# Centring and second norm of the second token half on ACT in place of DVE

## The diff under test

In the second half of the tokens (n = 1) the centring of the output projection and the second norm are ACT activations (Identity with a bias, and for the norm a scale, of one value per token). DVE makes the biases: the negated mean, and the negated mean times 1/sqrt. `centre_second` stands on ACT after the Silu of block 4, `norm_second` after that of block 7. The first half stays as it was.

```diff
 BY = dict(spread=4, weightsT0=7, divide=1, project=2, norms=2, ...
-          output=20, rstd3=22)
+          output=20, rstd3=22, centre=4, norm_second=7)
...
+        shift = sb("shift", [P, 2, HT])
...
             def norms(n):
                 at, src = blocks(n), tokens(Y[:, HN:])
                 dve.wait_ge(s_wo, n + 1)
                 yield from statistics(1, src, at)
-                yield from residual(1, x1, normed, src, x_in, at, n + 1)
+                if n == 0:
+                    yield from residual(1, x1, normed, src, x_in, at, n + 1)
+                    yield from statistics(2, x1[:, at, :], at)
+                    yield
+                    yield
+                    apply(2, normed, x1[:, at, :], at, n + 1).then_inc(s_xn2, 1)
+                    return
+                V.tensor_scalar(shift[:, 0, :], stats[1][:, 0, at], -1.0, None, ALU.mult).then_inc(s_mean, 1)
+                yield
+                yield
+                dve.wait_ge(s_centred, 1)
+                dve.wait_ge(s_rstd[1], 2)
+                for t in range(HT):
+                    col = at.start + t
+                    last = V.scalar_tensor_tensor(x1[:, col, :], normed[:, t, :], stats[1][:, 3, col:col + 1],
+                                                  x_in[:, col, :], ALU.mult, ALU.add)
+                yield from then(last)
                 yield from statistics(2, x1[:, at, :], at)
                 yield
-                yield
-                apply(2, normed, x1[:, at, :], at, n + 1).then_inc(s_xn2, 1)
+                dve.wait_ge(s_rstd[2], 2)
+                V.scalar_tensor_tensor(shift[:, 1, :], stats[2][:, 0, at], -1.0, stats[2][:, 3, at], ALU.mult,
+                                       ALU.mult).then_inc(s_shift, 1)
...
+            def centre_second():
+                act.wait_ge(s_mean, 1)
+                for t in range(HT):
+                    last = A.activation(normed[:, t, :], Y[:, HN + t * P:HN + (t + 1) * P], ACT.Identity,
+                                        bias=shift[:, 0, t:t + 1])
+                last.then_inc(s_centred, 1)
+            def norm_second():
+                act.wait_ge(s_shift, 1)
+                for t in range(HT):
+                    last = A.activation(normed[:, t, :], x1[:, HT + t, :], ACT.Identity, bias=shift[:, 1, t:t + 1],
+                                        scale=stats[2][:, 3, HT + t:HT + t + 1])
+                last.then_inc(s_xn2, 1)
...
                 if m == BY["weightsT"]:
                     weightsT(1)
+                if m == BY["centre"]:
+                    centre_second()
+                if m == BY["norm_second"]:
+                    norm_second()
```

More of the change, by code:

```diff
@@ L317, in program @@
         s_xn2 = sem("second_normed")
+        s_mean = sem("projection_mean_negated")
+        s_centred = sem("projection_centred")
+        s_shift = sem("second_shift")
         s_tp2 = sem("second_normedT_in_psum")
```

## The computation

```python
x = x + layernorm(attention(layernorm(x)))      # 16 heads of 8, relative positions
x = x + layernorm(moe(layernorm(x)))            # the "second norm" is the inner one here

def layernorm(x):                                # no scale or bias, eps 1e-5
    return (x - mean(x)) / sqrt(var(x) + eps)

def moe(x):                                      # x: tokens x 128
    scores = softmax(x @ gw + gb)                # 32 experts in 8 groups
    # best 4 groups by the sum of their top two, then the best 4 experts in them
    y = sum over experts e of weight[e] * ((silu(x @ w1[e] + b1[e]) * (x @ w3[e] + b3[e])) @ w2[e] + b2[e])
    return y + (silu(x @ sw1 + sb1) * (x @ sw3 + sb3)) @ sw2 + sb2
```

## The kernel as it stood

| what | value |
|---|---|
| time, 3 runs | 155.97 us median (155.93 to 156.13) |
| the profiled execution's own time, span of its slowest core (1) | 155.88 us, 154.1 us |
| busy, share of the span | PE 93%, DVE 76%, ACT 63%, POOL 41% |
| mean granted TensorE clock of the cores | 0.991 to 1.000 |
| DVE L629, the centring of the second half, two operations | 0.60 us from 108.44 |
| DVE L615, variance plus eps | 0.17 us at 108.36 and at 112.09 |
| POOL L481, 1/sqrt | 0.70 us from 108.61, 0.69 from 112.34 |
| DVE L635, the residual | 0.60 us from 109.93 |
| DVE L837, the product that frees an expert weights' bank | 0.42 us from 110.98, 0.42 from 113.59 |
| PE L1080, transposes of the second half's normed tokens | 0.38 us from 114.18 |
| ACT L1021, exponential of 128x32 from PSUM | 0.27 us at 117.16 |
| ACT L1038, ACT_TABLE_LOAD before the next Silu | 1.28 us from 117.80 |
| ACT idle before its Silus at 109.85, 111.06, 112.42, 113.64 | 1.18, 0.73, 0.89, 0.75 us |
| DVE idle before L837 at 119.61 | 0.78 us, released by ACT act L1038 |

### Its profile

One profiled execution on the slowest core, in us unless ns is written; L12 is line 12 of the kernel. 1 busy time (PEld: TensorE's weight loads), 2 busy tenths in 40 slices (PEclk: granted clock), 3 DMA queues, 4 the chain that ended last, 5 costly groups with the idle time before them and its releaser, 6 DMA issues.

```text
span 154.1 us, 4542 instructions; the slowest of 8 cores (153.2 to 154.1 us)
## 1 busy us (share of the span) xinstructions
PE 143.6 (93%) x1762; PEld 112.4 (73%) x1762; DVE 117.7 (76%) x318; ACT 97.0 (63%) x242; POOL 63.9 (41%) x88
## 2 busy tenths in 40 slices
PE   5999999999999999999998999899999979999970
PEld 5866465767567877877765767678989769999960
DVE  2868898788975977685899779708997997687663
ACT  3438699787677877775899899706359443334410
POOL 6298489899999994598011000020110000010001
PEclk9999999999999999999999999999999999999999
DMA  3010124005589107400000000000000000001001
GB/s 101 5 27 32 55 83 92 11 0 163 136 180 244 38 21 182 94 4 0 2 4 0 0 4 2 4 4 0 0 4 0 2 2 4 0 0 38 0 0 34
DMA packets 7039, 6.07 MB, mean 39 GB/s; under 512 B 739, under 2 KB 6378, under 8 KB 7018
## 3 DMA queue, kind: packets, MB, share of 16 engines
q1 hardware_dynamic: 6640, 5.64, 14.6%
q10 hardware_dynamic: 378, 0.14, 0.4%
HBM read 5.01 MB, written 0.77 MB: 38 GB/s over the span
## 4 chain that ended last, share of the span: by engine, by line
PE 56%; issue 15%; ACT 12%; DVE 12%; POOL 3%; POOLq 1%; DVEq 0%; ACTq 0%
PE T L1080 10%; PE O L1241 8%; ACT probs L991 8%; PE S L1214 6%; PE S L1205 5%; DVE neg_max L726 4%; PE T L1318 3%; PE T L1096 3%; PE S L1288 2%; POOL qp L510 2%; PE S L1290 2%; PE S L1289 2%; PE Y L1173 1%; DVE probsT L733 1%; PE Y L1089 1%
## 5 line engine op out<-in xcount | busy, mean ns | idle before, releaser
L726 DVE TENSOR_REDUCE neg_max<-S 128x1 f32<-128x512 f32 x64 | 41.0, 684 | 12.4 <-PE S L1214 11.9
L991 ACT ACTIVATE probs<-S,neg_max 128x512 f32<-128x512 f32 x64 | 43.4, 690 | 2.8 <-DVE neg_max L726 2.7
L1080 PE MATMUL T<-ident,probs 128*128 128x128 f32 x256 | 33.7, 273 | 0.9 <-ACT probsT L999 0.6
L1080 PEld LDWEIGHTS T<-ident,probs 128*128 128x128 f32 x256 | 28.6, 141 | 2.2 <-issue 0.9
L999 ACT ACTIVATE probsT<-T 128x512 f32<-128x512 f32 x35 | 20.8, 600 | 14.0 <-PE T L1080 13.8
L481 POOL TENSOR_TENSOR stats<-stats,mhalf 128x2 f32<-128x2 f32 (+1 forms) x7 | 5.2, 746 | 57.2 <-DVE stats L615 57.2
L1038 ACT ACTIVATE act<-S,late_cols 128x256 f32<-128x256 f32 x30 | 14.2, 474 | 18.8 <-PE S L1290 18.8
L1205 PE MATMUL S<-k_stack,qc 96*32 96x512 f16 (+11 forms) x320 | 20.1, 340 | 0.9 <-ACT k_stack L982 0.4
L733 DVE COPY probsT<-T 128x512 f32<-128x512 f32 x29 | 19.7, 680 | 1.0 <-PE T L1080 1.0
L1214 PE MATMUL S<-toep,qp 128*128 128x264 f16 (+23 forms) x128 | 18.5, 267 | 0.0
L843 DVE SCALAR_TENSOR_TENSOR h_sb<-S,late_cols,act 128x256 f32<-128x256 f32 x30 | 14.5, 484 | 5.2 <-PE O L1318 3.8
(11 more groups left out here) (209 smaller groups left out, 219.9 us busy)
## 6 DMA issues: line engine op xcount, KB each, us to landing
toep<-embedding_lines_dram SPq DMA_DIRECT2D x2, 192.0 KB
k_stack<-splits_dram SPq DMA_DIRECT2D x3, 128.0 KB, 2.7
q_stack<-splits_dram SPq DMA_DIRECT2D x3, 96.0 KB, 2.4
x_in<-in_L_attn_x SPq DMA_DIRECT2D x1, 256.0 KB, 2.9
splits_dram<-h_sb SPq DMA_DIRECT2D x1, 256.0 KB, 2.0
out_dram<-xn SPq DMA_DIRECT2D x2, 128.0 KB, 1.8
splits_dram<-act SPq DMA_DIRECT2D x1, 192.0 KB, 2.6
w<-in_L_ffn_sw SPq DMA_DIRECT2D x2, 64.0 KB, 2.2
```

What stands on the lines that cost most here:

```text
L726: V.tensor_reduce(neg_max[:, t:t + 1], S[t % NS][:, :], AX, ALU.max, negate=True).then_inc(s_m, 1)
L991: A.activation(probs[:, t % NE, :], S[t % NS][:, :], ACT.Exp, bias=neg_max[:, t:t + 1], accum_out=sums[:, t:t + 1]).then_inc(s_e, 1)
L1080: last = pe.transpose(bank[:, t * P:(t + 1) * P], src[:, t, :], ident[:, :])
```

## Measured

The kernel needs nearly the same time, 0.30% less.

The kernel with the change takes 155.51 us (155.46 to 155.57, 5 runs); before it took 156.00 us (155.93 to 156.24, 5 runs). The ratio is 0.9970, with a 95% interval of 0.9960 to 0.9981: 0.3 to 0.6 us faster.

A forecast was written before the change was run, and what follows sets the result against it. The prediction took TensorE to set the pace from 105 to 119 us, held up only by two waits for DVE; 155.97 - 0.3 = 155.67 us, stated as 155.68, range 155.3 to 156.1.

The forecast's parts named there:

- these two gaps: Two late starts of the expert-weight spread on TensorE, waiting for a bank DVE's product frees; 0.14 and 0.18, together 0.32 us.
- about 0.85 us ahead: DVE's lead after the stretch: two pairs of about 0.6 us leave, two operations of about 0.17 us come.
- the rest of DVE's lead: Lead beyond the gaps, said to be lost around 119 us where DVE waits for ACT's table load, which hangs on TensorE's logits.
- ACT's operations: Centring and norm on ACT: 0.3 us each, four fitting idle stretches before its Silus; the chain ends near 113.5 us.
- The other side: Slower kernel: longer handovers, norm reaching TensorE after 114.18, Silus queuing behind it on ACT; chance 0.13 of over 0.2% slower.
- 156.3 us: Time if the transposes wait half a microsecond for the norm while the gaps close.
- 155.67: Time in us worked out by moving everything behind 114 us up with TensorE by 0.3 us from 155.97.

## Review

### Why the prediction came out right, and what it had wrong

**The cause.** TensorE paced this stretch, and DVE held it up twice: the matmul that spreads expert weights waited for a bank that a product of DVE had to free, with 0.16 and 0.21 us of idle weight load ahead of it. With the centring off DVE the product came 0.46 us earlier for the first wait, and with both steps off it 0.89 us for the second (110.52 and 112.70 us against 110.98 and 113.59), and both waits vanished. From the output projection to the transposes of the normed tokens TensorE needed 7.71 us instead of 8.06, on every core. The forecast read these two gaps as 0.14 + 0.18 = 0.32 us; the starts shrank by 0.14 and 0.17, and with about 0.01 us at each of a few matmuls whose weight load had lost its lead it was 0.35. When DVE was given two pairs of operations that nobody reads at the old places, and ACT kept all its new work, both waits came back, the distance was 8.08 us and the time 1.0008 of the kernel before (0.9994 to 1.0021); the norm on ACT was late there too, so this run alone does not name the cause. An earlier normed tile is no part of the gain: before, the normed tokens lay ready at 113.67 us and TensorE loaded them at 114.08.

**How much lead was needed.** The forecast said that DVE would be about 0.85 us ahead and that 0.1 to 0.2 us would do for both gaps. Counted from the output projection, DVE's product for the second wait came 0.94 us earlier than before. About half of that did as much: with the centring alone on ACT, and the norm left on DVE, the two products came 0.51 and 0.50 us earlier, the distance was 7.71 us and the ratio 0.9971 (0.9960 to 0.9982), the same as with the whole change (0.9970). The norm's move contributes nothing that these runs show.

**The lead is lost at the table load.** The forecast said that the rest of DVE's lead would go where it waits for ACT near 119 us. Work of 1.2 us that nobody reads, put on DVE behind the two waits, left the distance at 7.71 us and everything behind it unchanged (11.45 us to the transposes of the gate's weights). Three larger waits of TensorE, 0.50, 0.21 and 1.06 us of idle weight load at 120.08, 121.49 and 125.63 before, were still there in the kernel after, to a hundredth the same size, and moved up with the rest. The reason that the forecast gave, that ACT's table load hangs on TensorE's logits, is not what the trace of the kernel before shows:

```profile
114.88 0.38 ACT L1011 ACTIVATE x_hl<-Y 128x256 f16<-128x256 f32 x1
115.26 0.47 ACT L1038 ACTIVATE act<-S,late_cols 128x256 f32<-128x256 f32 x1
115.64 0.61 PE L1089 MATMUL Y<-gw_sb,xnT 128*128 128x32 f32 x4
115.75 1.28 ACT L1015 ACT_TABLE_LOAD   x1
```

The logits (L1089) run until 116.25, while ACT's first table load stands behind a Silu and lasts until 117.03; the exponentials at 117.16 come behind it, when the logits are done. From its copy at 114.60, which the transposes of the normed tokens released, to the Silu at 119.10 ACT has no idle stretch. So what ends DVE's wait is this chain of ACT behind the transposes, 4.50 us from that copy to that Silu before and after; it moved up with them.

**The step that was mis-sized: ACT's operations.** The forecast took 0.3 us for each, between 0.27 for 32 columns and 0.38 for 256, and so some 0.6 us a pair, which would end the norm near 113.5 us. Centring took 0.36 us an operation (0.63 the pair), and the norm 0.49 (0.88 the pair); it ended at 113.69 us with the transposes at 113.88. The rows taken as bounds were copies with no operand per token, or fewer columns; the norm has two such operands, bias and scale. The Trainium skill, "ScalarE: Activation LUTs", section "What ACT_TABLE_LOAD costs", gives 186 ns + 0.833 ns a column for constants, about 93 ns more for each operand of one value per partition, and the same 93 ns of overlap between neighbours. An estimate from these figures is 0.39 and 0.48 us for these two forms, 0.68 and 0.87 us a pair. The trace agrees for the norm (0.49 and 0.88) and has the centring, which reads PSUM, a little shorter (0.36 and 0.63).

**The other side was closer than it looked.** The forecast named as the way to a slower kernel a norm that reaches TensorE too late. With the norm alone on ACT and the centring on DVE that is what happened: the shift, which is the norm's bias, was made only from 113.15 on, the norm ended at 114.23, the transposes came 0.21 us late for it, and the kernel took 1.0014 times as long as before (1.0002 to 1.0026). The whole change escapes this because the centring's move brings the chain forward: the shift is made from 112.61 on, and the norm ends 0.19 us before the transposes and 0.08 us before their weight load, which in the kernel with the late norm started 0.05 us behind the norm's end. The price that the forecast put on this side, 156.3 us, does not follow from its terms: half a microsecond of wait with the gaps closed is 155.97 - 0.32 + 0.5 = 156.15 us, and it gave the Silus that queue behind the norm no term of their own.

**The size of the time.** 155.67 was worked out and 155.51 measured. 0.35 of the 0.49 us between the medians is found in the traces; 0.35 is within the interval of 0.3 to 0.6. No line of the traces shows the other 0.14 us, and its cause stays open: in both profiles the cores reach the projection's matmuls at anything from 105.1 to 106.2 us, and this scatter, ahead of what was changed, decides which core is slowest.

### What to carry to other kernels

Look for the waits of the engine that sets the pace, and ask by how much the other engine's result is late: once it is in time, more work taken off that engine gains nothing there, and here one of the two moves gave all. Where an engine's program has a fixed place for the result of a moved operation, compare the operation's duration on its new engine with the slack before that place, and take the duration from a row with the same operands, not only the same width. The distance between two milestones on one engine, taken on all cores, showed 0.35 us to a hundredth, where 30 runs of the kernel before went from 155.36 to 156.55 us.

### What the hardware showed beside this

On ACT the norm of 128x128 from SBUF with bias and scale per partition took 0.88 us for two tiles, against 0.60 on DVE; the centring from PSUM with a bias alone took 0.63, against 0.60. On DVE the same subtraction without a second factor took 0.47 us a pair from SBUF and 0.60 from PSUM. Identity between two Silus brought no table load: ACT went from the Silu of block 4 to the centring at 108.68, and from the norm to the Silu at 113.59, without one. The Trainium skill, "ScalarE: Activation LUTs", section "Table sets: the hidden batching unit", says that cheap functions such as identity are in every set, and the trace agrees for the set that the Silus use.
